# C products of a selective scan on GpSimd, one operation of 1024 columns in place of two of 512

**Profiler page.** One profiled execution on the slowest core, in us unless ns is written; L12 is line 12 of the kernel. 1 busy time (PEld: TensorE's weight loads), 2 busy tenths in 40 slices (PEclk: granted clock), 3 DMA queues, 4 the chain that ended last, 5 costly groups with the idle time before them and its releaser, 6 DMA issues.

```text
span 4030.0 us, 92878 instructions
## 1 busy us (share of the span) xinstructions
PE 3707.4 (92%) x24616; PEld 3072.4 (76%) x24616; DVE 3691.7 (92%) x4936; ACT 3305.2 (82%) x6297; POOL 3657.7 (91%) x4442
## 2 busy tenths in 40 slices
PE   4899999999999999999999999999999999999998
PEld 2777777777777777777777777777777777777777
DVE  2999999999999999999999999999999999999996
ACT  2988888888888887888878888888888888888885
POOL 1899999999999999999999999998999999999997
PEclk8999999999999999999999999999999999999999
DMA  2222222222222222223222222222222222222222
GB/s 68 74 80 84 86 86 80 87 78 86 84 82 87 79 84 83 87 79 88 80 83 85 83 85 81 81 86 84 80 88 79 86 84 85 82 83 81 80 83 66
DMA packets 210661, 331.03 MB, mean 82 GB/s; under 512 B 25449, under 2 KB 78194, under 8 KB 210082
## 3 DMA queue, kind: packets, MB, share of 16 engines
q1 hardware_dynamic: 210082, 324.37, 26.2%
HBM read 306.46 MB, written 17.83 MB: 80 GB/s over the span
## 4 chain that ended last, share of the span: by engine, by line
PE 58%; issue 15%; POOL 11%; DVE 10%; ACT 3%; DVEq 1%; POOLq 0%; SPq 0%; DMA 0%; ACTq 0%
PE ps_j L1108 26%; PE ps_x L1226 16%; PE ps_a L1237 13%; POOL prod L681 6%; DVE h L1050 5%; POOL xb L695 2%; PE ps_j L1197 2%; DVE u L978 1%; POOL wide L666 1%; DVE xnT L996 1%; DVE acc L1038 1%; POOL dt L659 1%; ACT dA L857 1%; ACT xb L834 1%; POOL state L704 1%
## 5 line engine op out<-in xcount | busy, mean ns | idle before, releaser
L681 POOL TENSOR_TENSOR prod<-h,c_wide 128x512 f32<-128x512 f32 x2048 | 2638.6, 1293 | 249.6 <-DVE h L1050 164.0
L1050 DVE TENSOR_TENSOR_SCAN h<-dA,state,ps_x 128x512 f32<-128x512 f32 x2048 | 2586.5, 1270 | 232.8 <-PE ps_x L1226 148.7
L857 ACT ACTIVATE dA<-dt,A 128x512 f32<-128x512 f32 x2048 | 1468.0, 717 | 146.8 <-DVE h L1050 126.3
L834 ACT ACTIVATE xb<-duT,bc 128x256 f32<-128x256 f32 x3072 | 1431.5, 499 | 110.6 <-PE ps_x L1226 108.9
L1226 PE MATMUL ps_x<-ident,xb 128*128 128x128 f32 x8192 | 1255.8, 276 | 161.8 <-DVE h L1050 72.9
L1226 PEld LDWEIGHTS ps_x<-ident,xb 128*128 128x128 f32 x8192 | 975.8, 141 | 549.1 <-issue 194.5
L1237 PE MATMUL ps_a<-ident,prod 128*128 128x128 f32 x8192 | 1210.2, 273 | 25.3 <-ACT yT L847 24.6
L1237 PEld LDWEIGHTS ps_a<-ident,prod 128*128 128x128 f32 x8192 | 954.8, 141 | 32.0 <-issue 31.2
L1108 PE MATMUL ps_j<-w_exp,xnT 128*128 128x512 f32 x3072 | 924.1, 417 | 0.8 <-ACT duT L820 0.8
L1108 PEld LDWEIGHTS ps_j<-w_exp,xnT 128*128 128x128 f32 x3072 | 520.6, 190 | 67.6 <-ACT duT L820 1.1
L1108 PE MATMUL ps_j<-xnT,w_xz 128*128 128x512 f32 x1536 | 482.8, 423 | 22.7 <-DVE xnT L996 20.3
(11 more groups left out here) (125 smaller groups left out, 2533.0 us busy)
## 6 DMA issues: line engine op xcount, KB each, us to landing
c_wide<-c_rows SPq DMA_DIRECT2D x1024, 256.0 KB, 3.1
xin<-in_L_attn_x_dram SPq DMA_DIRECT2D x32, 512.0 KB, 4.8
acc<-in_L_attn_x_dram SPq DMA_DIRECT2D x32, 512.0 KB, 4.2
out_dram<-acc SPq DMA_DIRECT2D x128, 128.0 KB, 1.7
h<-in_L_attn_in_proj_w_dram SPq DMA_DIRECT2D x1, 1024.0 KB
dt<-in_L_ffn_We_dram SPq DMA_DIRECT2D x1, 1024.0 KB
u<-in_L_ffn_We_dram SPq DMA_DIRECT2D x1, 1024.0 KB
c_rows<-small SPq DMA_DIRECT2D x32, 32.0 KB, 2.6
```

The lines of the kernel that those rows point to most:

```text
L681: pool.tensor_tensor(prod[:, PROD_SLOT[i], :], h[:, m % H_SLOTS, kk, :], c_wide[:, C_SLOT[m], :], ALU.mult).then_inc(prod_ready, 1)
L834: act.activation(xb[:, XB_SLOT[m], t, :], duT[:, t, half * HD:(half + 1) * HD], ACT.Identity, scale=bc[:, ck.part, t, n:n + 1]).then_inc(x ...
L857: act.activation(dA[:, q % DT, :], dt[:, ck.part, k, :], ACT.Exp, scale=A[:, k, n:n + 1]).then_inc(dA_ready, 1)
L1050: dve.tensor_tensor_scan(h[:, m % H_SLOTS, kk, :], dA[:, q % DT, :], ps_x[X_SLOT[q]][:], state[:, slot_before(ck), n, k:k + 1], ALU.mult, ...
```

**Starting point.**

| what | value |
|---|---|
| median of 3 runs | 4031.52 us (4030.56 to 4033.55) |
| the profiled execution: time, span | 4031.79 us, 4030.0 us |
| PE, TensorE matmul, busy | 3707.4 us, 92% |
| DVE, VectorE, busy | 3691.7 us, 92% |
| POOL, GpSimd, busy | 3657.7 us, 91% |
| ACT, ScalarE, busy | 3305.2 us, 82% |
| granted TensorE clock, mean | 0.992 |

**Reference program.**

```python
xn = layernorm(x)
h  = xn @ fc1_w.T + fc1_b
xc, z = split(h @ in_proj_w.T)                    # 512 channels each
u  = silu(causal_conv4(xc) + conv_b)
dt_low, Bm, Cm = split(u @ x_proj_w.T)            # 16, 16, 16
dt = softplus(dt_low @ dt_proj_w.T + dt_proj_b)
A  = -exp(A_log)                                  # (512, 16)
for t: hstate = exp(dt_t * A) * hstate + (dt_t * u_t) * B_t   # 512 x 16 states
       y_t = sum_n hstate[:, n] * C_t[n]
y  = (y + u * D) * silu(z)
mamba = (y @ out_proj_w.T) @ fc2_w.T + fc2_b
gates = top2(softmax(xn @ Wg + bg)), made to add up to 1
moe   = sum over the two chosen experts of gate * (xn @ We[e] + be[e])
out   = x + mamba + moe
```

**Change tried.** The two products of a unit become one operation over 128x2x512 elements, with the C row read twice through a broadcast view; it starts when both scans of the unit are done. The product buffers go from five of one step to three of one unit (six steps). The product of a step is turned one step later. Four other edits come with it: the C row's buffer is freed by units; `gT` (the turned gates) is copied in two halves into spare partitions of `small`, with the output bias kept beside each half, so that `b_out_at` goes; `logitT` and `bcT` lie on other partitions; and ScalarE's first decays of a chunk wait only for the quarter of `dt` that they read.

```diff
-TURN_LAG = (7, 7, 6, 6) + (5,) * 28
+TURN_LAG = (8, 8, 7, 7) + (6,) * 28
-PROD_SLOTS = 5
+PROD_SLOTS = 3
-        prod = sb("prod", [P, PROD_SLOTS, CT])
+        prod = sb("prod", [P, PROD_SLOTS, HK, CT])
-        b_out_at = sb("b_out_at", [P, DM])
-        b_out = b_out_at[G0:G0 + NE + 1, :]
+        gT = [small[at:at + NE + 1, 0:CT // 2] for at in (0, 32)]
+        b_out = [small[at:at + NE + 1, CT // 2:CT] for at in (0, 32)]
...
-                wait(sp, prod_ready, ck.count(STEPS, HK * (unit_before(C_SLOT, m) + 1)))
+                wait(sp, prod_ready, ck.count(UNITS, unit_before(C_SLOT, m) + 1))
...
-            def multiply_c(ck, i):
-                m, kk = i // HK, i % HK
-                pool.wait_ge(scan_done, ck.count(STEPS, i + 1))
-                if kk == 0:
-                    pool.wait_ge(c_loaded[C_SLOT[m]], ck.count(C_LOADS[C_SLOT[m]], 16 * (m // C_SLOTS + 1)))
-                wait(pool, prod_turned, ck.count(STEPS, unit_before(PROD_SLOT, i) + 1))
-                pool.tensor_tensor(prod[:, PROD_SLOT[i], :], h[:, m % H_SLOTS, kk, :], c_wide[:, C_SLOT[m], :],
-                                   ALU.mult).then_inc(prod_ready, 1)
+            def multiply_c(ck, m):
+                pool.wait_ge(scan_done, ck.count(STEPS, HK * (m + 1)))
+                pool.wait_ge(c_loaded[C_SLOT[m]], ck.count(C_LOADS[C_SLOT[m]], 16 * (m // C_SLOTS + 1)))
+                wait(pool, prod_turned, ck.count(STEPS, HK * (unit_before(PROD_SLOT, m) + 1)))
+                pool.tensor_tensor(prod[:, PROD_SLOT[m], :, :], h[:, m % H_SLOTS, :, :],
+                                   c_wide[:, C_SLOT[m], :].unsqueeze(1).to_broadcast([P, HK, CT]), ALU.mult).then_inc(prod_ready, 1)
...
-                        multiply_c(ck, q)
+                        if q % HK == HK - 1:
+                            multiply_c(ck, q // HK)
...
-                if q == 0:
-                    act.wait_ge(dt_ready, ck.count(DT, DT))
+                if m % NSTATE == 0:
+                    act.wait_ge(dt_ready, ck.count(DT, k + 1))
...
-                        act.copy(gT[:], bank_of((GT, 0))[0:NE + 1, :]).then_inc(gT_ready, 1)
+                        for i in range(2):
+                            act.copy(gT[i], bank_of((GT, 0))[0:NE + 1, i * CT // 2:(i + 1) * CT // 2]).then_inc(gT_ready, 1)
...
-                wait(dve, prod_ready, ck.count(STEPS, q - HK * H_SLOTS + 1))
+                if kk == 0:
+                    wait(dve, prod_ready, ck.count(UNITS, m - H_SLOTS + 1))
...
-                pe.wait_ge(prod_ready, ck.count(STEPS, i + 1))
+                pe.wait_ge(prod_ready, ck.count(UNITS, i // HK + 1))
-                    last = pe.matmul(ps_a[t // 2][:, col:col + P], prod[:, PROD_SLOT[i], t * P:(t + 1) * P], ident[:],
+                    last = pe.matmul(ps_a[t // 2][:, col:col + P], prod[:, PROD_SLOT[i // HK], i % HK, t * P:(t + 1) * P], ident[:],
```

More of the change, by code:

```diff
@@ L146, in mamba_moe_kernel @@
     HIST = TAPS - 1
-    G0 = 64
+    BT0, L0 = 64, 96
     BC0 = 32
@@ L200, in mamba_moe_kernel @@
         small = sb("small", [P, CT])
-        logitT = small[0:NE, :]
-        bcT = small[BC0:BC0 + 2 * NSTATE, :]
-        gT = small[G0:G0 + NE + 1, :]
+        gT = [small[at:at + NE + 1, 0:CT // 2] for at in (0, 32)]
+        b_out = [small[at:at + NE + 1, CT // 2:CT] for at in (0, 32)]
+        bcT = small[BT0:BT0 + 2 * NSTATE, :]
+        logitT = small[L0:L0 + NE, :]
         xdR = sb("xdR", [P, CT], F32R)
@@ L297, in mamba_moe_kernel @@
         out_ready = sem("out_ready")
-        N_LOADS = 18 + KT + TB
+        N_LOADS = 16 + 2 * len(b_out) + KT + TB
         N_MEMSETS = 6 + NE
@@ L411, in side_taken @@
             return {
-                GT: (gT_ready, b.count(1, 1)), YG: (yd_ready, b.count(DT, k + 1)),
+                GT: (gT_ready, b.count(2, 2)), YG: (yd_ready, b.count(DT, k + 1)),
                 OUT: (out_ready, b.count(TB, k + 1)), Z: (z_ready, ck.count(DT, k + 1)),
@@ L441, in unit_before @@
             return at
-        PROD_SLOT = [i % PROD_SLOTS for i in range(STEPS)]
+        PROD_SLOT = [m % PROD_SLOTS for m in range(UNITS)]
         X_SLOT = [q % X_BANKS for q in range(STEPS)]
@@ L503, in _ @@
                 (s_gate, Wg.rearrange("(k p) e -> p k e", p=P)),
-                (b_out[0:NE, :], be),
-                (b_out[NE:NE + 1, :], fc2_b.rearrange("(a n) -> a n", a=1)),
-            ]
+            ]
+            for rows in b_out:
+                loads.append((rows[0:NE, :], be))
+                loads.append((rows[NE:NE + 1, :], fc2_b.rearrange("(a n) -> a n", a=1)))
             for k in range(KT):
@@ L935, in top2 @@
                 if n == N_GATE - 1:
-                    wait(dve, gT_ready, f.count(1, -1))
+                    wait(dve, gT_ready, f.count(2, -2))
                 logits = bank_of((LOGIT_TURN, 0))[:, 0:TB * NE].rearrange("p (t e) -> p t e", t=TB)
@@ L1158, in fill_front @@
                     for t in range(TB):
-                        last = pe.transpose(bank[:, t * NE:(t + 1) * NE], logitT[:, t * P:(t + 1) * P], ident[0:NE, 0:NE])
+                        last = pe.transpose(bank[:, t * NE:(t + 1) * NE], logitT[:, t * P:(t + 1) * P], ident[L0:L0 + NE, L0:L0 + NE])
                 elif kind == XC:
@@ L1172, in fill_front @@
                         last = pe.transpose(bank[:, t * NSTATE:(t + 1) * NSTATE], bcT[0:NSTATE, t * P:(t + 1) * P],
-                                            ident[BC0:BC0 + NSTATE, BC0:BC0 + NSTATE])
+                                            ident[BT0:BT0 + NSTATE, BT0:BT0 + NSTATE])
                 elif kind == DELTA:
@@ L1200, in fill_side @@
                         pe.wait_ge(yg_ready, b.count(DT, DT))
-                        pe.wait_ge(gT_ready, b.count(1, 1))
+                        pe.wait_ge(gT_ready, b.count(2, 2))
                     for i in (2 * part, 2 * part + 1):
@@ L1204, in fill_side @@
                     if part == 1:
-                        last = mm(bank[:, 0:DM], gT[:, k * P:(k + 1) * P], b_out, DT, DT + 1)
+                        last = mm(bank[:, 0:DM], gT[k // 2][:, k % 2 * P:(k % 2 + 1) * P], b_out[k // 2], DT, DT + 1)
                 elif kind == DUT_LATE:
```

**Effect.** New time over old: 1.0154, so slower.

The changed kernel took 4092.86 us (median of 4 runs, 4090.51 to 4093.60) against 4031.04 us for the kernel before in the same session: a ratio of 1.0154, 95% interval 1.0137 to 1.0172. It is slower by 1.5%, where about 0.8% faster was forecast.

The account below looks back on a forecast made before the run. Nothing was taken to bound the kernel alone: TensorE, VectorE and GpSimd were each busy nine tenths of the span. 4031 - 40 (GpSimd-bound stretches) + 10 (Silu slip) gave about 4000 us, range 3955 to 4045 us.

Parts of the forecast that it names:

- The scans, the transposes and ScalarE's work keep their sizes.: Across the kernel: the change leaves the scans, the transposes and ScalarE's work as long as before; no time counted for them.
- The wide product costs about 2370 ns, and GpSimd loses about 220 us of work.: GpSimd's products: 1024 columns take 2370 ns in place of 2586 ns, so 1024 pairs spare GpSimd about 220 us.
- About 40 us of it is on the path, in the two stretches where GpSimd is busy 15.66 of 16 us.: Each chunk's two GpSimd-bound stretches: 55 us if GpSimd alone led, counted as about 40 us since VectorE and TensorE are near-full.
- The Silu slips by 0.3 us a chunk, 10 us in all.: Edge sum before Silu: behind a wide product on GpSimd it ends later, delaying the Silu 0.3 us, 10 us in all.
- The way to a slower kernel: Lumped products delay xb quarter, clamp and Silu up to 1 us at two or three places a chunk: 4060 us; slower 0.22.

**Why the prediction was wrong.**

**The main cause.** A wide GpSimd product holds up VectorE's small operations for up to twice as long. The gate chain is 19 small VectorE operations (links) in each chunk, which work out the top-2 gates between the scans of steps 32 to 55. Its links that read two SBUF tensors, and one small tensor_scalar, stand still until the GpSimd operation under way, mostly a product, has ended: a `tensor_tensor` on 4 columns took 510 ns on average with products of 1.29 us and 1997 ns with products of 2.39 us, while a reduce, with one input, stayed at 155 ns. Single links also became shorter, as the products beside them moved (another `tensor_tensor` on 4 columns went from 1076 to 544 ns), so the total counts: 267.8 us before and 393.3 us after. It went with the width of the products in every run: 267.2 and 269.0 us in two runs of the changed kernel with narrow products, 394.5 us in one with wide products turned earlier. With every link but the first and the reciprocal turned into a short single-input operation, the changed kernel took 3918.0 us in place of 4092.9 us. With nine of those links stretched to the length of the blocked ones, still with one input, it took 4089.3 us. And with narrow products in six single buffers, the rest of the change kept, it took 3996.0 us, so the wide product with its pair buffers costs 97 us.

The Trainium skill states this rule in "SBUF — State Buffer", section "Who interferes with whom": a VectorE instruction with two SBUF inputs contends with a GpSimd instruction that reads SBUF, tensor_scalar can take the shared port pair too, tensor_reduce on this chip never does, and the loser blocks for the whole instruction. The trace agrees: in the changed kernel a `tensor_tensor` link took 1997 ns and the `tensor_scalar` link 1584 ns, against 155 ns for a reduce. The same section of the Trainium skill says that whoever issues first gets the shared ports; the trace agrees as far as the links go, since 339 of the 340 links over 250 ns before, and all 282 after, had started while the GpSimd operation was under way. No row here shows a product of GpSimd held up noticeably: products took 1293 ns on average in the kernel before and 1286 ns in the same kernel with a chain of short one-input links.

**"The scans, the transposes and ScalarE's work keep their sizes."** The scan did stay near 1.27 us. But this was the step that failed, by what it left out: VectorE's other work got no term in the sum, without a reason, and VectorE's busy time rose from 3691.7 to 3803.4 us. The signs were in the trace of the kernel before: an operation on 128x32 columns that lasts 1.10 us, and ends 0.05 us from the end of a GpSimd product, next to a reduce over as many columns at 0.15 us. The wide product was costed on its own engine alone.

**The wide product costs about 2370 ns, and GpSimd loses about 220 us of work.** Right for the product, at 2387 ns. Over all products that is 194 us less (2638.6 to 2444.3 us), but GpSimd's busy time fell by only 148 us (3657.7 to 3510.0 us): the records of neighbouring GpSimd operations overlap a little (a product's record and the next one by 42 ns on average before, 47 ns after), so a part of each operation's fixed time had never been time of its own.

**About 40 us of it is on the path, in the two stretches where GpSimd is busy 15.66 of 16 us.** The size was too small, and hidden behind the loss. With the short one-input chain on both sides the change is worth 111.6 us (4029.6 to 3918.0 us), and it comes all over the chunk: 0.88 us in steps 0 to 31, 1.21 us in steps 32 to 56, 1.46 us in the last seven. GpSimd was not the pace-setter in those two stretches alone; further on in the kernel before it is as full (the fifth busy time of a row):

```profile
2082.00:2098.00 16.00, 15.67 (x110) 13.08 (x109) 14.63 (x18) 14.24 (x29) 16.00 (x19) 1.00 0.23 73
2098.00:2110.00 12.00, 11.39 (x77) 9.20 (x74) 11.78 (x16) 10.56 (x22) 12.00 (x19) 1.00 0.25 71
```

Of the 111.6 us, 34 us belong to the change's lighter parts, that is, all but the wide product and its pair buffers (4030.0 to 3996.0 us, with narrow products in six single buffers); the rest, some 78 us, is an estimate of the wide product's gain, since the two were measured with different chains. The prediction gave the lighter parts nothing. One of them is plain in the runs: turning the products one step later lets TensorE pass the start of each half without waiting for ScalarE's copies of the sums; with the old lag put back there, that wait was 25.5 us again and the changed kernel 16 us slower.

**The Silu slips by 0.3 us a chunk, 10 us in all.** The wait has the forecast size; that it lengthened the kernel by as much, no run shows. ScalarE's wait for the edge sum ahead of the Silu was 1.6 us in total before, and is this after:

```profile
  POOL u L653: 11.4, 31
```

**The way to a slower kernel was named as products in lumps that hold up GpSimd's quarter of `xb`, its clamp of `dt` and the Silu.** The kernel did become slower, and 4060 us is not far off, but that is luck: the mechanism was another. ScalarE's wait for the clamp fell from 147.1 to 64.4 us, TensorE's wait of 59.5 us for GpSimd's `xb` is no longer among its rows, and with the chain of short one-input links the same lumps ran at 3918.0 us.

**Why the chain's waits had been free before.** Short one-input links cut the chain from 267.8 to 97.7 us and left the kernel before at 4029.6 us: 1.44 us a chunk won in steps 32 to 56 came back as 1.42 us in steps 57 to 63, and VectorE's wait for TensorE's `ps_x` rose from 148.7 to 286.2 us. The changed kernel gains 175 us by the same short links and loses 171 us when they are stretched. So the change moved the limit in these steps to VectorE, just as it made VectorE's waits longer. That GpSimd's load is what had set the limit before fits these numbers, and the fall of its share of the chain of waits from 11% to 2%; no run here took GpSimd's work alone away from the kernel before, so this part is inferred.

**What to carry to other kernels.**

When an operation of GpSimd is made longer, look at VectorE's small operations that run beside it: two SBUF inputs, or a tensor_scalar, can make each of them wait until it ends, and the profile shows that as busy time, not as a wait. Add up all of them, since single ones can become shorter when the work beside them moves. Compare the mean time of such a group with that of a one-input operation on the same shape, and count the excess as an amount that grows with the length of the GpSimd operation. Merging operations saves their fixed part only, here 199 ns a pair; 148 us less busy time on GpSimd came with 125 us more in VectorE's chain, and VectorE was the engine that paid.

**What the runs showed of the hardware.**

- A tensor_tensor of GpSimd on float32 took 1288 ns for 512 columns (narrow products, six single buffers) and 2387 ns for 1024, so 2.15 ns a column and about 190 ns for each operation. A line through 244 ns for 12 columns and 1293 ns for 512 gives 2367 ns for 1024, so the broadcast view of the C row, read twice, cost 20 ns at most if the line holds.
- With products of 2.4 us a `tensor_scalar` on 128x4 elements took 1584 ns on average, between 762 and 2122 ns; with products of 1.3 us it took 486 ns. Even an operation on four columns can wait for most of a product.
- Narrow products do badly in pair buffers released by pairs: with them the changed kernel took 4084.0 us, against 3996.0 us with the same bytes in six single buffers.
